# Decoder layer with a top-2 expert stage: 18 expert slots placed between the last attention stages, and expert results added onto one table of sums in DRAM

### What is the reference?

```python
x = _layernorm(x + _L0_attn_ref(x, w_qkv, b_qkv, w_proj, b_proj))
x = _layernorm(x + _L0_xattn_ref(x, ctx_1024, mask, Wq, Wkv, Wo))
# L0_ffn
logits = x_flat @ router_w.T
probs = jax.nn.softmax(logits, axis=-1)
weights, indices = jax.lax.top_k(probs, TOP_K)
hidden = jax.nn.relu(jnp.einsum('nc,ecf->nef', x_flat, w1))
out_all = jnp.einsum('nef,efc->nec', hidden, w2)
sel = jnp.take_along_axis(out_all, indices[:, :, None], axis=1)
out = jnp.sum(sel * weights[:, :, None], axis=1)
x = _layernorm(x + out)
```

### Which lines change?

- The first 18 slots take their rows from the lists as they stand after pair 13 (of 0 to 15), whole slots of 256 rows only. Their loads and their three stages on each engine are written into the fixed order of the last passes (`PE_TAIL` and its like). A first table is computed for them, a second for the other 53; 71 slots run in place of 72.
- W2 is loaded and split into its parts within that order too. Some buffers move so that slots and attention can be in work together, and `b_up` and `b_down` take turns on three PSUM banks.
- The results of slots are added by the indirect DMA (`compute_op=ALU.add`) onto `expert_sums`, one row of sums for each token. Since an addition reads and writes, a send waits for the two slots before it where the expert changes; the first seven wait always.
- The table of sums is zeroed by 16 writes of 768 KB, one for each pair, in the attention passes.
- The last stage loads one sum per row instead of two results, into eight buffers instead of four, and adds nothing.
- The order of stages in the steady passes is rearranged; `logits` comes one pass later, and the bias is added to x in four operations instead of one.

```diff
-CQ = 4
+CQ = 8
 SLOTS = TOPK * B * S // ROWS + E
+USED = SLOTS - 1
+EARLY = 18
+EARLY_PAIRS = 14
 SELF_SCALE = float(HD) ** -0.5
...
+PE_TAIL = [
+    ("logits", 0, 13), ("z", (1, 0), 15), ("pv", (0, 1), 15), ("z", (1, 1), 15), ("sx", 1, 14), ("rank", 0, 13),
...
+    ("x2_T", 1, 14), ("kx", 0, 15), ("qx", 0, 15), ("lgT", 0, 14), ("sx", 0, 15), ("logits", 0, 14), ("up", 0, None),
+    ("rT", 2, None), ("up", 1, None), ("sx", 1, 15), ("rank", 0, 14), ("down", 0, None), ("rT", 3, None),
+    ("nbxT", 0, 15), ("up", 2, None), ("zx", 0, 15), ("down", 1, None), ("nbxT", 1, 15), ("pvx", 0, 15),
+    ("zx", 1, 15), ("rT", 4, None), ("wo", 0, 15), ("pvx", 1, 15), ("up", 3, None), ("down", 2, None), ("wo", 1, 15),
+    ("rT", 5, None), ("up", 4, None), ("x2_T", 0, 15), ("down", 3, None), ("rT", 6, None), ("up", 5, None),
+    ("x2_T", 1, 15), ("down", 4, None), ("lgT", 0, 15), ("rT", 7, None), ("logits", 0, 15), ("up", 6, None),
+    ("down", 5, None), ("rT", 8, None), ("up", 7, None), ("rank", 0, 15), ("down", 6, None), ("rT", 9, None),
...
+    ("up", 16, None), ("down", 15, None),
+]
...
-    results = nc.dram_tensor("expert_results", (TOPK * B * S + 2 * E * ROWS, D), F32, kind="Internal").ap()
-    result_batches = results[0:TOPK * B * S, :].rearrange("(k b p t) c -> b p k (t c)", k=TOPK, b=B, t=T)
+    results = nc.dram_tensor("expert_sums", (B * S + 2 * E * ROWS, D), F32, kind="Internal").ap()
+    sum_groups = results[0:B * S, :].rearrange("(n b p t) c -> n p b (t c)", b=CB, p=P, t=T)
+    FILL = (B * S + 2 * E * ROWS) // PAIRS
...
-            for n in range(loop_end, PAIRS + LAST_PASSES):
-                one(n, n)
-
+            for name, arg, p in tail:
+                if p is None:
+                    b_stages[name](arg)
+                else:
+                    stages[name](p, arg)
+
+
+        def at_slot(stage):
+            return lambda n: stage(n // RING, n % RING)
 
         def b_passes(engine, stages):
-            def step(g, s, has=lambda k: True):
-                for k, stage in enumerate(stages):
-                    if stage is not None and has(k):
-                        stage(g if s >= k else g - 1, (s - k) % RING)
-            for s in range(RING):
-                step(0, s, lambda k: s >= k)
-            for s in range(RING):
-                step(1, s)
-            with engine.Fori(2, SLOTS // RING) as i:
+            with engine.Fori(EARLY // RING, SLOTS // RING - 1) as i:
                 for s in range(RING):
                     for k, stage in enumerate(stages):
                         if stage is not None:
                             stage(i if s >= k else i - 1, (s - k) % RING)
-            for s in range(RING - 1):
-                step(SLOTS // RING, s, lambda k: s < k)
+            for n in range(SLOTS - RING, USED + 2):
+                for k, stage in enumerate(stages):
+                    if stage is not None and n - k < USED:
+                        stage((n - k) // RING, (n - k) % RING)
 
         block = stack.enter_context(nc.Block())
 
...
+            def zero_sums(k):
+                sp.dma_start(results[bass.ds(k * FILL, FILL), :].rearrange("(n p) c -> p n c", p=P),
+                             pads[:, 0, 0, 0:D].unsqueeze(1).broadcast_to([P, FILL // P, D])).then_inc(sums_zeroed, 16)
+
+            zero_sums(PAIRS - 1)
...
+            def load_w2(_):
+                sp.wait_ge(*written(("oT", 1), PAIRS - 1))
+                sp.dma_start(w2_sb[:, :, :, :], w2.rearrange("e (f p) c -> p e f c", p=P)).then_inc(experts_loaded, 16)
 
             def load_rows(m, s):
                 row = sp.value_load(tab_row[0:1, bass.ds(m, 1)], min_val=0, max_val=E * CAP + (E - 1) * ROWS)
                 sp.dma_start(bx[:, s, :, :].rearrange("p t c -> p (t c)"),
                              lists[bass.ds(row, ROWS), :].rearrange("(p t) c -> p (t c)", t=T)).then_inc(bx_loaded[s], 16)
 
-            for s in range(RING):
-                load_rows(s, s)
-            with sp.Fori(0, SLOTS // RING - 1) as g:
+            def early_rows(n):
+                if n == 0:
+                    sp.wait_ge(ln1_var, PAIRS * NB)
+                    sp.wait_ge(rows_sent, 16 * TT * TOPK * EARLY_PAIRS)
+                    sp.wait_ge(table_ready, 2)
+                if n >= RING:
+                    sp.wait_ge(bempty[4 + n % 2], (n - RING) // 2 + 2)
+                load_rows(n, n % RING)
+
+            passes(sp, SP_ORDER, SP_TAIL, {"xload": load_x, "ctxload": load_ctx, "maskload": load_mask},
+                   {"w2load": load_w2, "load": early_rows}, PAIRS - 1)
+            sp.wait_ge(tab_pad_ready, 1)
+            sp.wait_ge(pads_ready, 1)
+            for e in range(E):
+                row = sp.value_load(tab_pad[0:1, e:e + 1], min_val=0, max_val=E * CAP - ROWS)
+                sp.dma_start(lists[bass.ds(row, ROWS), :].rearrange("(p t) c -> p (t c)", t=T),
+                             pads[:, e, :, :].rearrange("p t c -> p (t c)")).then_inc(pads_written, 16)
+            sp.wait_ge(rows_sent, 16 * TILES * TOPK)
+            sp.wait_ge(unused_written, 16)
+            sp.wait_ge(pads_written, 16 * E)
+            sp.wait_ge(table_ready, 4)
+            with sp.Fori(EARLY // RING - 1, SLOTS // RING - 2) as g:
                 for s in range(RING):
                     sp.wait_ge(bempty[4 + s % 2], HALF * g + s // 2 + 2)
                     load_rows((g + 1) * RING + s, s)
+            for s in range(USED - (SLOTS - RING)):
+                sp.wait_ge(bempty[4 + s % 2], HALF * (SLOTS // RING - 2) + s // 2 + 2)
+                load_rows(SLOTS - RING + s, s)
 
             for n in range(SENDS):
-                sp.wait_ge(by_sent[n], 16 * T * (SLOTS // SENDS))
-
-            def load_sums(n, j):
-                q = n % CQ
-                sp.dma_start(cy_of[q // 2][:, q % 2, j, :, :], result_batches[n * CB + j])\
-                  .then_inc(cy_loaded[q * CB + j], 16)
-
-            def store_group(n):
+                sp.wait_ge(by_sent[n], 16 * T * len(range(n, USED, SENDS)))
+
+            def load_sums(n):
+                sp.dma_start(csum(n % CQ).rearrange("p (b t) c -> p b (t c)", b=CB), sum_groups[n])\
+                  .then_inc(cy_loaded[n % CQ], 16)
+
+            for n in range(CQ):
+                load_sums(n)
+            for n in range(C_GROUPS):
                 sp.wait_ge(cout_ready, n + 1)
-                sp.dma_start(out_groups[n], csum[:, n % CQ, :, :].rearrange("p (b t) c -> p b (t c)", b=CB))\
+                sp.dma_start(out_groups[n], csum(n % CQ).rearrange("p (b t) c -> p b (t c)", b=CB))\
                   .then_inc(cout_stored[n % CQ], 16)
-
-            for n in range(CQ):
-                for j in range(CB):
-                    load_sums(n, j)
-            for n in range(C_GROUPS):
-                if n + CQ < C_GROUPS:
-                    for j in range(CB):
-                        sp.wait_ge(csum_ready[j], n + 1)
-                        load_sums(n + CQ, j)
-                if n >= 2:
-                    store_group(n - 2)
-            for n in range(C_GROUPS - 2, C_GROUPS):
-                store_group(n)
+                if n >= 1 and n - 1 + CQ < C_GROUPS:
+                    sp.wait_ge(cout_stored[(n - 1) % CQ], 16)
+                    load_sums(n - 1 + CQ)
...
             def b_up(g, s):
                 pe.wait_ge(w1_now_ready, g * RING + s + 1)
                 pe.wait_ge(bempty[s % 2], HALF * g + s // 2 + 2)
-                pe.wait_ge(bempty[2 + s % 2], HALF * g + s // 2 + 1)
+                before = s - 3 if s >= 3 else s + 3
+                if not isinstance(g, int) or g * RING + s >= 3:
+                    pe.wait_ge(bempty[4 + before % 2], HALF * (g if s >= 3 else g - 1) + before // 2 + 2)
                 for f in range(F // P):
-                    mm = split_mm(psum[2 + s % 2][:, f * ROWS:(f + 1) * ROWS],
+                    mm = split_mm(psum[2 + s % 3][:, f * ROWS:(f + 1) * ROWS],
                                   lambda a, c: w1_now[:, s % 2, a, c * F + f * P:c * F + (f + 1) * P],
                                   lambda b, c: bxT[:, s % 2, b, c * ROWS:(c + 1) * ROWS])
                 mm.then_inc(bfull[2 + s % 2], 1)
 
             def b_down(g, s):
+                if isinstance(g, int):
+                    pe.wait_ge(table_ready, 1 if g * RING + s < EARLY else 3)
                 e = pe.value_load(tab_e[0:1, bass.ds(g * RING + s, 1)], min_val=0, max_val=E - 1)
                 pe.wait_ge(bempty[2 + s % 2], HALF * g + s // 2 + 2)
-                pe.wait_ge(bempty[4 + s % 2], HALF * g + s // 2 + 1)
+                if isinstance(g, int) and g + s == 0:
+                    pe.wait_ge(w2_ready, 4)
                 for t in range(T):
-                    mm = split_mm(psum[4 + s % 2][:, t * D:(t + 1) * D],
+                    mm = split_mm(psum[2 + s % 3][:, t * D:(t + 1) * D],
                                   lambda a, f: bhT[:, s % 2, a, f * ROWS + t * P:f * ROWS + (t + 1) * P],
```

(181 more changed lines are left out.)

114 lines of the change are left out of this document (32 added, 82 removed), and 55 rows, old and new, of tables (ACT_ORDER, ACT_TAIL, DVE_ORDER, DVE_TAIL).

### Where does the old version spend its time?

How to read it: one execution, slowest core, us unless ns; L and a number is a source line. 1 busy time by engine, 2 the same in 40 slices (tenths; PEclk the granted TensorE clock), 3 DMA queues, 4 the chain that set the end, 5 groups by cost and what they waited for, 6 DMA issues and landing times.

```text
span 1274.2 us, 34025 instructions
## 1 busy us (share of the span) xinstructions
PE 1039.8 (82%) x11012; PEld 856.1 (67%) x11013; DVE 911.0 (71%) x2580; ACT 835.6 (66%) x2543; POOL 423.8 (33%) x420
## 2 busy tenths in 40 slices
PE   3367999999999999999999999996529999999200
PEld 2345677776776777777767767765329999999200
DVE  3526678678787787886877877865258888888555
ACT  1545877888878878888888788773215555555244
POOL 0001023143142331331432413322235555556555
PEclk9567999999999999999999999998659999999655
DMA  4040001010110110110101101101824555555696
GB/s 103 1 150 27 1 28 59 12 53 33 34 51 21 43 53 10 51 55 13 51 33 34 51 17 43 41 20 39 277 83 140 161 165 163 155 158 160 227 368 238
DMA packets 62194, 109.03 MB, mean 86 GB/s; under 512 B 14272, under 2 KB 23232, under 8 KB 62144
## 3 DMA queue, kind: packets, MB, share of 16 engines
q1 hardware_dynamic: 45936, 72.25, 18.5%
q0 software_dynamic: 13056, 35.80, 7.6%
q10 hardware_dynamic: 3152, 0.34, 0.3%
HBM read 55.74 MB, written 52.63 MB: 85 GB/s over the span
## 4 chain that ended last, share of the span: by engine, by line
PE 68%; DVE 11%; issue 6%; ACT 6%; POOL 4%; DMA 3%; DVEq 0%; SPq 0%; ACTq 0%; POOLq 0%
PE bank L557 40%; PE bank L617 4%; ACT bank L944 3%; PE bank L766 3%; PE bank L647 3%; PE bank L871 3%; DVE sb_nmax L1148 2%; PE bank L680 2%; PE bank L796 2%; PE bank L642 2%; POOL sb_pads L1519 2%; PE bank L811 2%; PE bank L786 1%; PE bank L758 1%; PE bank L567 1%
## 5 line engine op out<-in xcount | busy, mean ns | idle before, releaser
L944 ACT ACTIVATE bank<-bank,sb_nmax 128x256 f32<-128x256 f32 x512 | 231.4, 460 | 67.2 <-DVE sb_nmax L1148 67.2
L557 PE MATMUL bank<-sb_split_area 128*128 128x256 f32 (+1 forms) x1344 | 244.7, 336 | 12.4 <-DVE sb_split_area L1115 12.4
L557 PEld LDWEIGHTS bank<-sb_split_area 128*128 128x128 f32 x1344 | 203.6, 192 | 44.6 <-issue 19.1
L1496 POOL DMA_INDIRECT expert_rows<-sb_x,sb_place x128 | 130.2, 1017 | 266.8 <-DVE sb_place L1343 228.3
L1508 POOL DMA_INDIRECT expert_results<-sb_w,sb_bdest x144 | 138.5, 962 | 112.3 <-DVE sb_w L1413 87.8
L1148 DVE TENSOR_REDUCE sb_nmax<-bank 128x2 f32<-128x512 f32 x256 | 158.9, 684 | 8.6 <-PE bank L617 7.9
L1476 POOL TENSOR_TENSOR sb_rstd<-sb_var_eps,sb_minus_half 128x2 f32<-128x2 f32 x64 | 47.8, 751 | 333.6 <-DVE sb_var_eps L1203 333.6
L962 ACT ACTIVATE sb_w<-bank 128x512 f32<-128x512 f32 x256 | 133.3, 626 | 31.6 <-PE bank L647 31.6
L557 PE MATMUL bank<-sb_split_area,sb_qk_area 128*128 128x256 f32 x864 | 120.2, 289 | 1.2 <-DVE sb_qk_area L1399 1.2
L557 PE MATMUL bank<-sb_split_area,sb_bhT 128*128 x864 | 115.1, 282 | 0.1
L1030 ACT CAST sb_split_area<-bank 128x512 fp32r<-128x512 f32 x72 | 42.3, 587 | 109.8 <-PE bank L871 109.8
(11 more groups left out here) (174 smaller groups left out, 2165.0 us busy)
## 6 DMA issues: line engine op xcount, KB each, us to landing
sb_bx<-expert_rows SPq DMA_DIRECT2D x72, 258.0 KB, 2.9
sb_w<-expert_results SPq DMA_DIRECT2D x32, 512.0 KB, 6.1
sb_x_tm<-in_x SPq DMA_DIRECT2D x16, 512.0 KB, 3.4
out<-sb_pads SPq DMA_DIRECT2D x16, 512.0 KB, 6.3
expert_rows<-sb_pads SPq DMA_DIRECT2D x8, 774.0 KB, 6.2
sb_w<-in_L_ffn_w SPq DMA_DIRECT2D x2, 2048.0 KB, 16.7
sb_ctx_tm<-in_ctx SPq DMA_DIRECT2D x16, 240.0 KB, 3.7
expert_results<-sb_w,sb_bdest POOLq DMA_INDIRECT x144
```

Of the source, the lines that this page charges most:

```text
L557: mm = pe.matmul(dst, lhs(a, c), rhs(b, c), start=(c == 0 and a == b), stop=(c == C - 1 and a == 1))
L944: last = nc.scalar.activation(ps[:, t * S:(t + 1) * S], ps[:, t * S:(t + 1) * S], ACT.Exp, bias=nmax[:, b, t, h:h + 1], accum_out=esum[:, ...
L1496: pool.indirect_dma_start(lists, bass.IndirectOffsetOnAxis(ap=place[:, i, k:k + 1], axis=0), x2[:, k, i, :], None).then_inc(rows_sent, 16)
```

### How long did it take before?

| | us |
|---|---|
| median of 3 runs | 1275.92 (1275.22 to 1276.58) |
| the profiled execution | 1276.08 |
| its span in the trace | 1274.2 |
| TensorE busy | 1039.8 (82%) |
| VectorE busy | 911.0 (71%) |
| ScalarE busy | 835.6 (66%) |
| GpSimd busy | 423.8 (33%) |

### Faster or slower?

New time over old: 1.0369, so slower.

| | before | after |
|---|---|---|
| median, us | 1276.25 (1275.22 to 1277.24) | 1324.20 (1321.23 to 1324.89) |
| ratio | | 1.0369, 95% interval 1.0352 to 1.0386 |
| span of the profiled execution, us | 1274.2 | 1321.7 |

The account below looks back on a forecast made before the run. TensorE was taken to bound attention to 860 us and the late slots, a latency chain the stretch between, nearly full DMA the end. Terms -30 - 3 - 25 + 2 = -56 gave 1220; forecast 1219 us, 8 in 10 between 1198 and 1242.

Parts of the forecast that it names:

- about 2 us lost: Slots behind attention: adding transfers issue at 2 x 0.96 of 3.26 us a slot on GpSimd, otherwise idle; about 2 us lost.
- The waits between slots: At a change of expert: adding transfers wait for the two before; counted within the about 2 us lost.
- The strongest way to the other side: Last 53 slots: adding transfers take over 5 us a slot, 95 us more, end near 1310 us; chance of slower 0.06.
- Early slots: From 860 to 950 us: 18 slots fill idle TensorE time, about 30 of 50.6 us back.
- the change leaves its work there as it is: Up to about 860 us: TensorE is the limit and its work unchanged, so nothing booked.
- The last stage: After the last slot: sums in DRAM halve the loads, 63 instead of 88 us, 25 us gained.
- VectorE and the tables limit this stretch: From 860 to 950 us: VectorE needs 93 of 90 us with 18 slots added, and two tables besides.
- The slot left out: Slots behind attention: one slot fewer gives 3.3 us.

### Why was the prediction wrong?

The forecast was 1219 us, 56 us faster; the kernel took 1324.2, 48 us slower. **The main cause is that an indirect DMA that adds costs far more than one that writes, and that this lies on the path.** It keeps GpSimd for 1.56 us where a plain one takes 0.96, and with two in each slot GpSimd, not TensorE, sets the pace of the slots. With plain writes in place of the additions (which lose one of the two expert results of each row), and all else as changed, the kernel took 1252.4 us: 72 us less. With the adding put alone onto the kernel before, it took 1332.2 us, 55 us more than that kernel.

Below, the early slots are the 18 placed between the last attention stages, slots 0 to 17, and a step is the time from the send of one slot's results to the next.

1. **The step that failed most: "about 2 us lost" for adding, where it cost 72.** It took the 0.96 us of GpSimd from rows of a plain transfer and called GpSimd idle for the rest of the 3.26 us of a slot. An adding transfer keeps GpSimd for 1.56 us, and 0.30 us pass before the next: two make 3.73 us, over TensorE's 3.26. The nearest row was that of another kind of transfer, so no row carried this term. In the kernel after, 44 of 52 steps behind slot 18 took 3.83 us.

2. **The waits between slots were in the same term, and weren't hidden either.** Where the expert changes, a send must wait until the two slots before have landed. An adding transfer takes 3.9 us to land, the send starts its issue only then, and such a step takes 6.66 us. With GpSimd at 3.73 us a slot there is no slack to catch up. With plain writes there is: the same waits made steps of up to 5.4 us, but steps down to 2.5 made up for them and the mean was 3.27. Adding onto two places per row, so that no such wait was needed, gave 1287.4 us in a single execution: 37 us of the 72 go with the waits, 35 are what adding costs without them. Under "DMA: Bandwidth & Descriptors", section "Rules for kernel authors", the Trainium skill says why they can't be left out where rows meet: an accumulate reads its destination and writes it later with nothing held in between, so an earlier one's semaphore has to be waited for. No run here left the wait out on shared rows, so none shows that loss. Nor does the profile show the read: it counts 47.08 MB read from HBM with additions and with plain writes alike.

3. **The strongest way to the other side had the right mechanism at the wrong size.** It said that adding transfers would pace the last slots, at over 5 us each, and end near 1310 us, with a chance of 0.06 for slower. They took 4.27 us (221.9 us over 52 steps), and the time came out higher still, since the passes and the early slots gave less. In the kernel before, GpSimd needed 2 x (0.96 + 0.30) us of the 3.26 us of a slot; the 0.74 us left was all that a longer issue could use up. Seen so, a chance of 0.06 was far too small.

4. **Early slots: TensorE did fill up, but the sum was far off.** About 30 us were booked for them and 3.3 for the slot left out. Both alone, with plain sends, made the kernel 7 us faster (1269.5 us). TensorE was busy for 82 of 100 us from 860 to 960. But two things took the gain:
   - The rows of pair 13 (of 0 to 15), which the early slots need, came 14.6 us later, as each steady pass took 51.2 us for 50.25. Here "the change leaves its work there as it is" failed: the work was the same, its order was not. Which part of the new order costs this stays open; putting one pair of stages back changed nothing (1269.3 us).
   - From 960 to 1001 us TensorE was idle for 15 of 41 us, in three gaps. The first came while GpSimd sent the last routed rows ahead of slot results; the second with 8 us of table on VectorE, placed ahead of slots 11 to 17; the third with 9 us of pad writes on SyncE, and 5.7 us for these to land and for the first late rows to load. That VectorE and the tables limit this stretch was said. The row sends and the pad rows weren't.

5. **The last stage came out as forecast.** 63 instead of 88 us were forecast, 25 gained. From the last send to the end it took 57.4 us for 84.1, so 26.7 us gained. The DMA engines are near full in both (0.82 and 0.87 of their time), and a third fewer bytes took a third less time. The stage also got eight buffers for four and lost its additions; no run separates these.

6. **The slot left out:** 3.3 us were forecast, and a step took 3.25 us in the kernel before. No run had this alone.

The sum as it came out, from the times of sends in the traces: slot 18 is sent 24.3 us later, 52 steps at 4.27 us against 53 at 3.25 add 49.9, the last stage takes off 26.7: +47.5 us, the difference of the spans.

### What carries over to other kernels?

Before a transfer is given another operation, price its issue on GpSimd and its landing anew: the issue of the plain kind is no bound for it. Compare what they add per step with the slack of the stage (here 0.74 us), and not with the idle share of the engine, which looked ample at 41 of 100 us. A gap filled with early work pays only as long as that work flows. So go through the fixed order of each engine for the small serial steps (tables, pad writes, row sends, loads) that stand between the slots or before the next ones.

### What did the runs show of the hardware?

- An indirect DMA of 128 rows of 1 KB that adds in DRAM: 1.56 us of GpSimd (plain: 0.96), 3.6 to 5.2 us from issue to landing with a median of 3.9 (from 1050 to 1250 us), 144 packets (plain: 48) for the same bytes. Its queue's share of the 16 DMA engines is 15.6%, and 8.0% with plain writes. The bytes that the profile counts as read from HBM are 47.08 MB in both, so it doesn't show a read of the target, and what the added packets are stays open.
- The Trainium skill, "DMA: Bandwidth & Descriptors", section "SWDGE vs HWDGE vs iDMA", says that accumulating in a DMA is done only from GpSimd, whose processor builds the descriptors in software. In the traces here the issue on GpSimd grows by 1.6 times and the number of packets by 3; no run shows that one makes the other.
- With TensorE idle for 17 of 100 us in short gaps, from 1050 to 1150 us, its granted clock was 0.97 (0.90 to 1.00 in pieces of 50 us up to 1250; the upper level, 2.4 GHz, is 1.00), so the pace of GpSimd cost time by the gaps and hardly by the clock.
- Longer gaps cost clock as well. With the early slots alone TensorE was idle for 6.1 us and the next 12 matmuls took 2.93 us; in the full stretch behind, 12 such matmuls took 1.67 us. The granted clock was 0.81 from 960 to 1001 us, with three such gaps, and 0.98 in the 100 us behind.
